# A graph layer on one core: the scores of the target nodes fetched by seven gathers at the start instead of sixteen small transfers per chunk

## The chip, the core and the metric

The kernel runs on one core of a Trainium2 chip. The metric is the device time of one execution in microseconds. It was 2013.24 us before (median of 3 runs, 2013.04 to 2013.96). A change of about 0.2%, 4 us, is what such measurements can tell from none.

## The reference

A graph layer with attention on edges: 12500 nodes, 200000 edges sorted by target (`dst`), 64 features, two heads. Each edge has a score per head, made of a part of its own (`el`, from the source node and the edge's features) and a part of its target node (`er`, two numbers per node). The scores pass a softmax over the edges of a target, and the weighted edges are summed per target; a batch norm, a relu and the residual end it.

```python
h = jnp.maximum(_layernorm(x), 0.0)
h_edge = ((h[src] + bond) @ W).reshape(-1, H, D)
el = jnp.einsum('ehd,hd->eh', h_edge, attn_l)
er = jnp.einsum('nhd,hd->nh', (h @ W).reshape(-1, H, D), attn_r)
s = el + er[dst]
s = jnp.where(s > 0, s, NEG_SLOPE * s)
ex = jnp.exp(s - segment_max(s, dst)[dst])
alpha = ex / segment_sum(ex, dst)[dst]
ft = segment_sum(h_edge * alpha[..., None], dst)   # then mean of heads, batch norm, relu
return x + y                                       # y: what that gives
```

## The kernel before

**Tiling.** The edges are cut into 49 chunks (NCH) of 4096 (CHUNK), a chunk into 16 groups (CG) of 256 edges (GROUP), a group into two tiles of 128 rows. As the edges are sorted by target, the targets of one group lie in a window of 32 nodes (WIN) that begins at the group's base node.

**Head.** DVE, ACT and PE normalise all nodes and write two tables to memory: `h_tab` (64 features and two scores of each node as a source) and `er_tab` (two scores of each node as a target, L462 to L464). Chunks 0 and 1 (RAW = 2) don't wait for `h_tab`: POOL gathers raw rows of `x` for them, 64 gathers, and DVE normalises these by itself.

**Loop.** From chunk 2 on POOL gathers rows of `h_tab`, 32 gathers of 128 rows a chunk (27 in the last), all at L576. A gather of quarter k of chunk c waits until the buffer two chunks earlier is free (`e_ok`), and some gathers wait for a step of an earlier chunk to keep a pace (`keep_step`). For each quarter DVE copies the source scores out of the landed rows (L1008) and adds the turned edge features (L1011, `make_e`). PE collects a chunk's scores in one bank: `bond_scores`, `near_scores`, `far_scores` (L845). ACT copies them out (L699), DVE takes maxima (L1235 to L1264), ACT the exponential, PE turns it, DVE multiplies it with a one-hot of the targets (L1288), PE sums the edges (L908) and DVE adds the sums to `acc` (L1316). For the next chunk DVE then runs `make_near` and, once quarter 1 has landed, `penalties` (L1131 to L1142). Of finished nodes, blocks of the output are divided on the way (`z_block`, L1195 to L1201).

**The target scores.** For chunk c, SP's `load_own` (L469) reads the 16 base nodes out of `offs` into registers and issues 16 transfers of 256 bytes, the `er` run of each group's window, into `er_run[:, c % 2]`. `offs` is made by DVE at L1158. PE turns the 16 runs by eight small products with columns of the identity (`own_turn`, L829) into PSUM, `own_ps`. DVE's L1154 in `make_near` multiplies these with the mask `own` into `er_st`, the weights of `near_scores` (L837).

**Order.** A second path for edges that are not sorted so is in the code and does not run here. The program's order on each engine is written by hand; engines wait for each other by semaphores. SP's loop is `load_bond(c)`, `load_own(c)`, `load_dst(c)`, and `load_dst` waits until the scores of the previous chunk have been added (L443). PE's order in the head is `turn(1, k)`, `own_turn(0)`, `near_scores(0)`; in `chunk(c)` it calls `own_turn(c + 1)` behind the wait on `open_exp`. DVE's order in the head ends with `make_e(1, k)`, `make_near(0)`, and then chunk 0. POOL's order is the 64 gathers of raw rows, a wait on `src_in` and `htab_in`, and the 1499 gathers of table rows.

Of the kernel before, what the change touches and what calls it, by code (L numbers as in the profile page):

```python
# [4 lines left out]
N, E, F, H = 12500, 200000, 64, 2  # L5
# [8 lines left out]
RAW = 2  # L14
LEAD = 6
CHUNK = CG * GROUP
NCH = -(-E // CHUNK)
NGR = -(-E // GROUP)
NGP = NCH * CG
# [5 lines left out]
assert FULL + 1 == NGR  # L25
FH = F + H
NB4 = 4
EPAD = NGP * GROUP
NACC = N + WIN
NP_, NB = 125, 100  # L30
# [22 lines left out]
    return max(0, min(c - LAG + 1 + 2 * (c == NCH - 1), ZIN))  # L53


def gnn_kernel(nc, x, src, dst, ea, w_l, gb_l, src_l, dst_l, dst_pad, dst_n, dst_r, base_l, base_q, ea_t, out):
    f32, i32, u8 = mybir.dt.float32, mybir.dt.int32, mybir.dt.uint8
    ALU, ACT, AX = mybir.AluOpType, mybir.ActivationFunctionType, mybir.AxisListType

# [4 lines left out]
    with ExitStack() as ctx:  # L64
        def sb(name, shape, dt=f32):
            return ctx.enter_context(nc.sbuf_tensor(name, shape, dt))

        def sem(name):
            return ctx.enter_context(nc.semaphore(name))
# [23 lines left out]
        srcI = sb("srcI", [P, NCH, EPP, CG], i32)  # L93
        rel_i = sb("rel_i", [P, NCH, EPP, CG], i32)
        rel = rel_i[:, :, :, :].bitcast(f32)
        er_run = sb("er_run", [CG, 2, WIN, H])
        er_st = sb("er_st", [P, NB4, H, CG])
        own = sb("own", [P, NB4, CG])
        elh = sb("elh", [P, 2, EPP, H, CG])
        offs = sb("offs", [P, CG], i32)  # L100
        raw_mv = sb("raw_mv", [P, 2, EPP, CG])
        ident = sb("ident", [P, P])
        ones = sb("ones", [P, P])
# [121 lines left out]
        tgt = p_m[:, 128:128 + NCH * NB4]  # L225
        iota = p_m[:, 512 - WIN:512]
        sL = p_r[0:R2, 0:GROUP]
        own_ps = p_m[:, 336:336 + H * NB4].rearrange("p (h b) -> p h b", h=H)
        odd_ps = p_r[:, 0:1]
        ln_m, ln_r = p_r[:, 0:NB], p_r[:, NB:2 * NB]  # L230
        wb_ps = p_q[:, 0:H * F]
# [20 lines left out]
        gat_in = [[sem(f"gat_in{q}_{k}") for k in range(NQ)] for q in range(2)]  # L252
        htab_in = sem("htab_in")
        ertab_in = sem("ertab_in")
        offs_in = sem("offs_in")
        offs_ok = sem("offs_ok")
        own_in = [sem(f"own_in{i}") for i in range(2)]
        own_turned = sem("own_turned")
        xres_in = sem("xres_in")
        out_in = sem("out_in")  # L260
# [112 lines left out]
            return [(j, g) for g in range(k * GQ, (k + 1) * GQ) for j in range(EPP)  # L373
                    if (c * CG + g) * GROUP + j * P < E]

        def far_regs(c, o0, o1, last, which):

            return nc.values_load_multi_w_load_instructions(
                offs[c:c + 1, o0:o1], engines=[which], min_val=0, max_val=last,
                skip_runtime_bounds_check_because="src and dst hold numbers of nodes")[1]  # L380

        er_bytes = er_tab.bitcast(u8)

        def gathers_upto(c, k):
            return sum(len(tiles_of(i, k)) for i in range(c % 2, c + 1, 2))

# [40 lines left out]
        def _(sp):  # L427
# [26 lines left out]
                             bass.AP(base_q.tensor, a * NCH * NB4, [[0, WIN], [1, NCH * NB4]])).then_inc(base_in, 16)  # L454
            sp.dma_start(rel_i[:, :], dst_l[:, :]).then_inc(dst_in, 16)
            load_dst(0)
            sp.dma_start(offs[0:NCH, 0:CG], base_l.rearrange("(c g) -> c g", g=CG)).then_inc(offs_in, 16)
            load_bond(1)

            sp.wait_ge(er_ok, 1)  # L460
# [5 lines left out]
            for p0, p1 in zip(PS, PS[1:]):  # L466
                sp.dma_start(h_tab.rearrange("(p b) f -> p b f", b=NB)[p0:p1], hrow[p0:p1]).then_inc(htab_in, 16)

            def load_own(c):  # L469

                if c >= 2:
                    sp.wait_ge(own_turned, c - 1)
                for g, n0 in enumerate(far_regs(c, 0, CG, N * H * 4, ENG.SP)):
                    sp.dma_start(er_run[g:g + 1, c % 2, :, :].rearrange("o n h -> o (n h)").bitcast(u8),
                                 er_bytes[bass.ds(n0, WIN * H * 4)].rearrange("(o n) -> o n", o=1)).then_inc(own_in[c % 2], 16)

            sp.wait_ge(ertab_in, 48)
            sp.wait_ge(offs_ok, 1)
            load_own(0)
            for c in range(1, NCH):  # L480
                if c >= 2:
                    load_bond(c)
                load_own(c)
                load_dst(c)

            sp.wait_ge(sums_made, 2 * (NCH - 1))
# [30 lines left out]
        def _(pool):  # L517
# [51 lines left out]
            def gather(c, k):  # L569
                q = c % 2  # L570
                if c >= 2:
                    pool.wait_ge(e_ok, NQ * (c - 2) + k + 1)
                for n, (j, g) in enumerate(tiles_of(c, k), EPP * GQ * k):
                    keep_step(c, n)
                    row = gat[q][:, j, g, 0:F] if c < RAW else gat[q][:, j, g, :]
                    pool.indirect_dma_start(out=row, out_offset=None, in_=x if c < RAW else h_tab,  # L576
                                            in_offset=bass.IndirectOffsetOnAxis(ap=srcI[:, c, j, g:g + 1], axis=0)
                                            ).then_inc(gat_in[q][k], 16)
# [3 lines left out]
                gather(0, k)  # L582
            for k in range(NQ):
                gather(1, k)
            pool.wait_ge(src_in, 16)
            pool.wait_ge(htab_in, 32)
            for c in range(RAW, NCH):
# [31 lines left out]
        def _(act):  # L619
# [102 lines left out]
                        act.wait_ge(last_read, 1)  # L722
                    z_keep(b, zT_made, zT_ok)

            act.wait_ge(offs_ok, 1)
            for c in range(NCH - 1):
                chunk(c)
            with if_flag(act, ENG.Activation):
# [23 lines left out]
        def _(pe):  # L752
# [68 lines left out]
                           start=(i == 0), stop=False, skip_group_check=True)  # L821
                m.then_inc(bond_scored, 1)

            def own_turn(c):

                pe.wait_ge(own_in[c % 2], 16 * CG * (c // 2 + 1))
                for a in range(CG // NB4):
                    for hd in range(H):
                        m = mm(own_ps[a * WIN:(a + 1) * WIN, hd, :], er_run[:, c % 2, :, hd], ident[0:CG, a * NB4:(a + 1) * NB4],  # L829
                               start=True, stop=True)  # L830
                m.then_inc(own_turned, 1)

            def near_scores(c):
# [24 lines left out]

            for k in range(NQ):
                turn(1, k)  # L860
            own_turn(0)
            near_scores(0)

            def chunk(c):

                new_z = range(z_upto(c - 1), z_upto(c)) if c >= LAG else range(0)
                if c == NCH - 1:
                    pe.wait_ge(sums_added, 2 * c)
                    z_block(NZ - 4, z_made, zT_ok)
                    z_turn(NZ - 5, z_ok, zT_made)  # L870
                far_scores(c)
                for b in z_seen(c) if c < NCH - 1 else [NZ - 4]:
                    z_turn(b, z_ok, zT_made)
                if c == NCH - 1:
                    pe.wait_ge(e_ok, NQ * c + NQ - 1)
                    z_block(NZ - 3, z_made, zT_ok)
                    z_block(NZ - 2, z_made, zT_ok)
                if RAW <= c + 1 < NCH:
                    turn(c + 1, 0)
                if c < NCH - 1:  # L880
                    for b in new_z:
                        pe.wait_ge(sums_added, 2 * c)
                        z_block(b, z_made, zT_ok)
                if RAW <= c + 1 < NCH:
                    turn(c + 1, 1)
                pe.wait_ge(open_exp, c + 1)
                if c + 1 < NCH:
                    own_turn(c + 1)
                mm(fb_ps, ones[0:1, 0:F1], fexp[:, :], start=True, stop=True).then_inc(open_all, 1)
                pe.wait_ge(p_ok, c + 1)  # L890
                for j in range(EPP):
                    m = nc.tensor.transpose(p_e[:, :, j, :], pT[:, j * P:(j + 1) * P], ident[0:R2, 0:R2])  # L892
                m.then_inc(p_turned, 1)
                if RAW <= c + 1 < NCH:
                    turn(c + 1, 2)
                if c == NCH - 1:
                    z_turn(NZ - 3, z_ok, zT_made)
                    pe.wait_ge(zT_ok, NZ - 3)
                pe.wait_ge(e_ok, NQ * (c + 1))
                for i, (g0, g1) in enumerate(sums_of(c)):  # L900
                    if g0 == 0 or c == NCH - 1:
                        pe.wait_ge(scaled_ok, c + 1 + i)
                    if c and g0 % 8 == 0:
                        pe.wait_ge(sums_added, 2 * (c - 1) + g0 // 8 + 1)
                    for g in range(g0, g1):
                        bank, w0 = sum_home(c, g)
                        for j in range(EPP):
                            m = mm(bank[0:F1, w0:w0 + H * WIN], edge[c % 2][:, j, g, :],  # L908
                                   scaled[:, j * CG + g, :, :].rearrange("p h w -> p (h w)"),
                                   start=(j == 0), stop=(j == EPP - 1))  # L910
                    m.then_inc(sums_made, 1)
                if RAW <= c + 1 < NCH:
                    turn(c + 1, 3)
                if c + 1 < NCH:
                    bond_scores(c + 1)
                    near_scores(c + 1)
# [49 lines left out]
        def _(dve):  # L966
# [180 lines left out]

            def make_near(c):

                dve.wait_ge(own_turned, c + 1)  # L1150
                dve.wait_ge(near_in, 16 * (c + 1))
                also(v.tensor_tensor(ohT, ohT_i[:, :, :], view(tgt[:, c * NB4:(c + 1) * NB4], [[1, NB4], [0, GROUP]]),  # L1152
                                     ALU.is_equal))
                v.tensor_tensor(er_st[:, :, :, :], view(own_ps, [[1, NB4], [NB4, H], [0, CG]]),  # L1154
                                view(own[:, :, :], [[CG, NB4], [0, H], [1, CG]]), ALU.mult).then_inc(near_ok, 1)

            dve.wait_ge(offs_in, 16)
            step(v.tensor_scalar(offs[0:NCH, 0:CG], offs[0:NCH, 0:CG], float(N), float(H * 4), ALU.min, ALU.mult))  # L1158
            signal(offs_ok)
            dve.wait_ge(odd_sum, 1)  # L1160
            step(v.tensor_scalar(flag_n[:, 0:1], odd_ps[BP:BP + 1], 0.0, None, ALU.is_gt))

# [16 lines left out]
            scored(1)  # L1179
            for k in range(NQ):  # L1180
                make_e(1, k)
            make_near(0)
            dve.wait_ge(ident_ok, 1)
            step(v.tensor_tensor(fold[:, 0, :].rearrange("p (r f) -> p r f", r=NR), view(ident[:, :], [[0, NR], [1, F]]),
# [297 lines left out]
```

## Time and profile before

| | us |
|---|---|
| median of 3 runs | 2013.24 |
| profiled execution, its own time | 2014.32 |
| its span, first to last instruction | 2012.5 |
| POOL busy | 1490.4 (74%) |
| DVE busy | 1067.0 (53%) |
| PE busy | 977.5 (49%) |
| ACT busy | 120.6 (6%) |
| granted TensorE clock, mean | 0.68 of full |

Busy shares are means over the whole span; where the time is set is read from the chain of work that ended last, and from the order of time on the engine that this chain runs through. "Issue" in a chain or a wait is time in which an engine waited for nothing that the profile shows. A time such as 83.93 is counted from the start of the span.

### The profile page before, as it was taken

Reading aid. Unit: us, or ns where it says so; the run is one execution under the profiler, and the core shown is the slowest. Engines: PE = TensorE matmul, PEld = TensorE weight load, DVE = VectorE, ACT = ScalarE, POOL = GpSimd, SP = SyncE. Lnnn points to the kernel's source line nnn. Section 1 sums busy time; section 2 is a strip of 40 time slices with the busy share of each in tenths; the row PEclk is TensorE's granted clock in tenths of the full one; section 3 lists DMA queues with packets and bytes.
Section 4 is the critical chain, followed back from the end, with each engine's and each line's share of the span. In section 5 each row is a group of like instructions: output and inputs, shape, how many; then the busy total and the mean of one; then the engine's idle time right before and its main releaser. Section 6 shows DMA issues by size and latency. Waiting matters only on the chain.

```text
span 2012.5 us, 22337 instructions
## 1 busy us (share of the span) xinstructions
PE 977.5 (49%) x6924; PEld 746.7 (37%) x6924; DVE 1067.0 (53%) x3131; ACT 120.6 (6%) x243; POOL 1490.4 (74%) x1573
## 2 busy tenths in 40 slices
PE   2547545444544554445444544454445444544455
PEld 2435334333433343334333333343334333433345
DVE  7888554445444544554455445544554455435555
ACT  2420000000000000000000000000000000000002
POOL 7777777777777777777777777777777777777771
PEclk9867766666666676666666776677667766766677
DMA  7333322322232223222322232223222322232225
GB/s 202 93 92 92 92 60 60 90 61 60 60 87 65 60 60 91 60 60 60 89 62 59 60 91 60 59 60 91 61 60 60 92 59 60 60 91 60 60 39 133
DMA packets 72398, 149.35 MB, mean 74 GB/s; under 512 B 29854, under 2 KB 32712, under 8 KB 65752
## 3 DMA queue, kind: packets, MB, share of 16 engines
q0 software_dynamic: 50016, 52.85, 15.1%
q1 hardware_dynamic: 21146, 91.29, 13.3%
q10 hardware_dynamic: 1112, 3.73, 0.8%
q8 instruction: 56, 0.92, 0.2%
q14 instruction: 68, 0.56, 0.1%
HBM read 141.16 MB, written 6.60 MB: 73 GB/s over the span
## 4 chain that ended last, share of the span: by engine, by line
POOL 71%; issue 23%; PE 2%; DVE 2%; DMA 1%; ACT 0%; ACTq 0%; SPq 0%; DVEq 0%; POOLq 0%
POOL work L576 71%; PE p_s L790 1%; DMA acc<-in_x 1%; PE pt L779 0%; DMA h_tab<-acc 0%; DVE acc L1051 0%; DVE acc L1049 0%; PE po L908 0%; PE pt L960 0%; DVE acc L1058 0%; DMA work<-h_tab,srcI 0%; PE po L960 0%; DVE work L1035 0%; PE p_r L960 0%; PE pt L908 0%
## 5 line engine op out<-in xcount | busy, mean ns | idle before, releaser
L576 POOL DMA_INDIRECT work<-h_tab,srcI x1499 | 1425.6, 951 | 457.3 <-issue 457.3
L1008 DVE COPY elh<-work 128x16 f32<-128x16 f32 x196 | 39.4, 201 | 802.6 <-DMA work<-h_tab,srcI 802.5
L845 PE MATMUL p_s<-ident,elh 128*32 128x128 f32 x196 | 50.2, 409 | 586.4 <-DVE elh L1008 586.4
L908 PE MATMUL po<-scaled,work 128*65 128x64 f32 x3104 | 292.3, 281 | 57.1 <-issue 54.1
L908 PEld LDWEIGHTS po<-scaled,work 128*65 128x65 f32 x3104 | 286.9, 197 | 74.9 <-issue 74.1
L811 PE MATMUL pt<-ident,work 128*128 128x128 f32 x784 | 187.8, 387 | 146.9 <-DVE work L1011 146.8
L845 PEld LDWEIGHTS p_s<-ident,elh 128*32 128x32 f32 x196 | 25.9, 155 | 612.2 <-DVE elh L1008 607.8
L811 PEld LDWEIGHTS pt<-ident,work 128*128 128x128 f32 x784 | 137.8, 207 | 160.4 <-DVE work L1011 159.7
L820 PE MATMUL p_s<-work,wpair 128*32 128x256 f32 x784 | 182.7, 387 | 1.6 <-DVEq L982 1.6
L1316 DVE TENSOR_TENSOR acc<-acc,po 65x64 f32 x776 | 168.5, 217 | 27.9 <-PE po L908 1.4
L1011 DVE TENSOR_TENSOR work<-work,pt 128x512 f32<-128x512 f32 x196 | 132.9, 678 | 0.7 <-PE pt L811 0.6
L820 PEld LDWEIGHTS p_s<-work,wpair 128*32 128x32 f32 x784 | 83.6, 112 | 85.6 <-issue 13.0
L1288 DVE TENSOR_TENSOR scaled<-onehot,p_m 128x2048 f32<-128x2048 f32 x48 | 109.3, 2278 | 1.6 <-PE p_m L892 1.6
L699 ACT ACTIVATE s_raw<-p_s 32x256 f32<-32x256 f32 x49 | 18.3, 373 | 1452.9 <-PE p_s L845 1452.9
L837 PE MATMUL p_s<-ohT_i,er_st 128*32 128x256 f32 x392 | 94.3, 384 | 1.8 <-DVE er_st L1154 1.8
L762 PEld LDWEIGHTS p_q<-wz,acc 65*125 65x125 f32 x376 | 83.2, 324 | 0.5 <-issue 0.5
L762 PE MATMUL p_q<-wz,acc 65*125 65x65 f32 x376 | 82.6, 399 | 0.0
L576 POOL DMA_INDIRECT work<-in_x,srcI x64 | 63.7, 995 | 20.8 <-issue 18.9
L829 PE MATMUL p_m<-ident,er_run 16*32 16x4 f32 x784 | 20.2, 194 | 87.2 <-ACT fexp L705 87.2
L837 PEld LDWEIGHTS p_s<-ohT_i,er_st 128*32 128x32 f32 x392 | 43.5, 111 | 44.0 <-DVE er_st L1154 1.9
L1145 DVE TENSOR_TENSOR onehot<-p_m,rel_i 128x1024 f32<-128x1024 f32 x49 | 59.6, 1216 | 0.0
L1152 DVE TENSOR_TENSOR ohT_i<-ohT_i,p_m 128x1024 f32<-128x1024 int32 x49 | 59.3, 1210 | 0.0
(189 smaller groups left out, 917.1 us busy)
## 6 DMA issues: line engine op xcount, KB each, us to landing
work<-in_ea_t SPq DMA_DIRECT2D x49, 1024.0 KB
ohT_i<-in_dst_n SPq DMA_DIRECT2D x49, 512.0 KB, 3.6
work<-h_tab,srcI POOLq DMA_INDIRECT x1499, 2.5
er_run<-er_tab SPq DMA_DIRECT2D x784, 0.2 KB
h_tab<-acc SPq DMA_DIRECT2D x1, 2887.5 KB
work<-in_x SPq DMA_DIRECT2D x1, 2800.0 KB
out<-work SPq DMA_DIRECT2D x5, 448.0 KB
acc<-in_x ACTq DMA_DIRECT2D x3, 672.0 KB
```

Source lines behind the costliest of these rows:

```text
L576: pool.indirect_dma_start(out=row, out_offset=None, in_=x if c < RAW else h_tab, in_offset=bass.IndirectOffsetOnAxis(ap=srcI[:, c, j, g:g ...
L762: m = mm(z_bank(b)[0:NP_, c0:c0 + F1], view(acc[0:F1, hd, 0:1], [[NR, NP_]], b * ZBL + r), wz[:, hd, :], start=True, stop=True)
L811: m = nc.tensor.transpose(pt[n % 2][:, (j * 2 + i) * P:(j * 2 + i + 1) * P], bt[c % 2][:, 2 * k + i, j * P:(j + 1) * P], ident[:, :])
L820: m = mm(sT_ps, wpair[:, i, :, :].rearrange("p h g -> p (h g)"), bt[c % 2][:, i, :], start=(i == 0), stop=False, skip_group_check=True)
L837: m = mm(sT_ps, er_st[:, b, :, :].rearrange("p h g -> p (h g)"), ohT[:, b, :], start=False, stop=False, skip_group_check=True)
L845: m = mm(sT_ps[:, j * P:(j + 1) * P], elh[:, c % 2, j, :, :].rearrange("p h g -> p (h g)"), ident[:, :], start=False, stop=True, skip_grou ...
L908: m = mm(bank[0:F1, w0:w0 + H * WIN], edge[c % 2][:, j, g, :], scaled[:, j * CG + g, :, :].rearrange("p h w -> p (h w)"), start=(j == 0), ...
L1011: v.tensor_tensor(edge[q][:, :, GQ * k:GQ * (k + 1), 0:F], part_h[:, :, :, 0:F], pt[k % 2][:, :].rearrange("p (j g f) -> p j g f", j=EPP, ...
L1145: step(v.tensor_tensor(onehot[:, :, :], view(iota, [[0, CT], [1, WIN]]), view(rel[:, c], [[1, CT], [0, WIN]]), ALU.is_equal))
L1152: also(v.tensor_tensor(ohT, ohT_i[:, :, :], view(tgt[:, c * NB4:(c + 1) * NB4], [[1, NB4], [0, GROUP]]), ALU.is_equal))
L1288: v.tensor_tensor(scaled[:, :, :, :], view(onehot[:, :, :], [[WIN, CT], [0, H], [1, WIN]]), view(p_m[:, 0:H * CT], [[1, CT], [CT, H], [0, ...
L1316: added = v.tensor_tensor(at, at, bank[0:F1, w0:w0 + H * WIN].rearrange("p (h w) -> p h w", h=H), ALU.add)
```

## The change

`load_own`, `offs` and DVE's L1158 go. A list of base nodes, 128 by 7 (`er_idx`), is loaded by SP in the place of `offs`. Behind the 64 gathers of raw rows POOL waits for this list and for `er_tab`, and issues seven gathers with 256 bytes per row, one row for each of the 784 groups (six of 128 rows and one of 16). PE turns all of them at once in the head into a bank of PSUM, `po[0]`, by 56 products (8 chunks at a time, 4 quarters, 2 heads); DVE copies this to SBUF, `er_all`, by two copies ahead of `make_near(0)`. In the loop `own_turn` and its waits are gone, and DVE's multiplication in `make_near` reads `er_all` instead of `own_ps`.

```diff
-        own_ps = p_m[:, 336:336 + H * NB4].rearrange("p (h b) -> p h b", h=H)
...
-            sp.dma_start(offs[0:NCH, 0:CG], base_l.rearrange("(c g) -> c g", g=CG)).then_inc(offs_in, 16)
+            sp.dma_start(er_idx[:, :], base_o).then_inc(er_idx_in, 16)
...
-            def load_own(c):
-
-                if c >= 2:
-                    sp.wait_ge(own_turned, c - 1)
-                for g, n0 in enumerate(far_regs(c, 0, CG, N * H * 4, ENG.SP)):
-                    sp.dma_start(er_run[g:g + 1, c % 2, :, :].rearrange("o n h -> o (n h)").bitcast(u8),
-                                 er_bytes[bass.ds(n0, WIN * H * 4)].rearrange("(o n) -> o n", o=1)).then_inc(own_in[c % 2], 16)
-
-            sp.wait_ge(ertab_in, 48)
-            sp.wait_ge(offs_ok, 1)
-            load_own(0)
             for c in range(1, NCH):
                 if c >= 2:
                     load_bond(c)
-                load_own(c)
                 load_dst(c)
...
+            pool.wait_ge(er_idx_in, 16)
+            pool.wait_ge(ertab_in, 48)
+            er_runs = er_tab.rearrange("(n o) -> n o", o=1)
+            for q in range(NOG):
+                n = min(P, NGP - q * P)
+                pool.indirect_dma_start(out=er_run[0:n, q].rearrange("p n h -> p (n h)"), out_offset=None, in_=er_runs,
+                                        in_offset=bass.IndirectOffsetOnAxis(ap=er_idx[0:n, q:q + 1], axis=0)
+                                        ).then_inc(own_in, 16)
             pool.wait_ge(src_in, 16)
             pool.wait_ge(htab_in, 32)
...
-            act.wait_ge(offs_ok, 1)
...
+            def own_turn():
+
+                pe.wait_ge(own_in, 16 * NOG)
+                for q in range(NOG):
+                    n, cs = min(P, NGP - q * P), min(OC, NCH - q * OC)
+                    for a in range(CG // NB4):
+                        for hd in range(H):
+                            c0 = q * OWC + hd * OC * NB4
+                            m = mm(po[0][a * WIN:(a + 1) * WIN, c0:c0 + cs * NB4], er_run[0:n, q, :, hd],
+                                   view(ident[0:n, :], [[CG, cs], [1, NB4]], a * NB4), start=True, stop=True)
                 m.then_inc(own_turned, 1)
...
-            own_turn(0)
+            own_turn()
             near_scores(0)
...
-                if c + 1 < NCH:
-                    own_turn(c + 1)
...
-                dve.wait_ge(own_turned, c + 1)
                 dve.wait_ge(near_in, 16 * (c + 1))
...
-                v.tensor_tensor(er_st[:, :, :, :], view(own_ps, [[1, NB4], [NB4, H], [0, CG]]),
+                v.tensor_tensor(er_st[:, :, :, :], view(er_all[:, :], [[1, NB4], [OC * NB4, H], [0, CG]], c // OC * OWC + c % OC * NB4),
...
-            dve.wait_ge(offs_in, 16)
-            step(v.tensor_scalar(offs[0:NCH, 0:CG], offs[0:NCH, 0:CG], float(N), float(H * 4), ALU.min, ALU.mult))
-            signal(offs_ok)
...
+            dve.wait_ge(own_turned, 1)
+            whole = NCH // OC
+            step(v.tensor_copy(er_all[:, 0:whole * OWC], po[0][:, 0:whole * OWC]))
+            step(v.tensor_copy(view(er_all[:, :], [[OC * NB4, H], [1, NCH % OC * NB4]], whole * OWC),
+                               view(po[0][:, :], [[OC * NB4, H], [1, NCH % OC * NB4]], whole * OWC)))
             make_near(0)
```

Here OC = 8 chunks share one gather, NOG = 7 and OWC = 64 columns per gather.

## Rows read from the trace of the kernel before

**Rows 1.** The page's busy us, share of the span, instructions, by engine

```profile
PE 977.5 (49%) x6924; PEld 746.7 (37%) x6924; DVE 1067.0 (53%) x3131; ACT 120.6 (6%) x243; POOL 1490.4 (74%) x1573
```

**Rows 2.** The page's chain that ended last, shares of the span

```profile
POOL 71%; issue 23%; PE 2%; DVE 2%; DMA 1%; ACT 0%; ACTq 0%; SPq 0%; DVEq 0%; POOLq 0%
```

**Rows 3.** The page's groups: busy us, mean ns, idle before, releaser

```profile
L576 POOL DMA_INDIRECT work<-h_tab,srcI x1499 | 1425.6, 951 | 457.3 <-issue 457.3
```

**Rows 4.** Line 576: duration ns min/median/max, first and last start us

```profile
L576 POOL DMA_INDIRECT work<-h_tab,srcI x1499: 940/945/1140, 87.1 to 1968.5; - x188
L576 POOL DMA_INDIRECT work<-in_x,srcI x64: 940/945/2528, 3.6 to 83.9; - x64
```

**Rows 5.** Waits of POOL: us in total, times, longest us

```profile
POOL work L576 <- issue: 476.2, 1561, 0.6
```

**Rows 6.** POOL in time order, 83–90 us: start, us, instruction, idle before

```profile
83.93 2.53 POOL L576 DMA_INDIRECT work<-in_x,srcI  x1 [0.30 <-issue]
87.10 0.94 POOL L576 DMA_INDIRECT work<-h_tab,srcI  x1 [0.65 <-issue]
88.35 0.95 POOL L576 DMA_INDIRECT work<-h_tab,srcI  x1 [0.30 <-issue]
```

**Rows 7.** SP's queue in time order, at 71 us

```profile
71.24 0.77 SPq L462 DMA_DIRECT2D er_tab<-acc  x2
```

**Rows 8.** Waits of SP's queue

```profile
SPq L444 <- PE p_s L837: 1441.5, 48, 36.6
```

**Rows 9.** DVE in time order, 83 to 87 us

```profile
83.85 1.78 DVE L1126 TENSOR_TENSOR rel_i<-rel_i,acc 128x1568 f32<-128x1568 int32 x1
85.67 0.17 DVE L1158 TENSOR_SCALAR offs<-offs 49x16 int32<-49x16 int32 x1
85.99 0.17 DVE L1161 TENSOR_SCALAR flag_n<-p_r 1x1 f32<-1x1 f32 x1
```

**Rows 10.** DVE in time order, 70 to 123 us

```profile
70.39 0.37 DVE L1119 COPY acc<-p_s 125x200 f32<-125x200 f32 x1
...
116.08 1.21 DVE L1152 TENSOR_TENSOR ohT_i<-ohT_i,p_m 128x1024 f32<-128x1024 int32 x1
...
122.53 0.42 DVE L1235 SCALAR_TENSOR_TENSOR p_r<-s_raw 32x256 f32<-32x256 f32 x1 [2.84 <-ACT s_raw L699]
```

**Rows 11.** PE in time order, 113 to 138 us

```profile
115.37 0.41 PE L829 MATMUL p_m<-ident,er_run 16*32 16x4 f32 x16
...
120.96 1.06 PE L845 MATMUL p_s<-ident,elh 128*32 128x128 f32 x4
...
131.64 6.12 PE L908 MATMUL po<-scaled,work 128*65 128x64 f32 x64 [2.47 <-DVE scaled L1288]
```

**Rows 12.** POOL in time order, four gathers between 132 and 312 us

```profile
132.17 0.94 POOL L576 DMA_INDIRECT work<-h_tab,srcI  x1 [0.30 <-issue]
...
290.36 0.95 POOL L576 DMA_INDIRECT work<-h_tab,srcI  x1 [0.30 <-issue]
...
302.93 0.94 POOL L576 DMA_INDIRECT work<-h_tab,srcI  x1 [0.30 <-issue]
...
310.44 1.08 POOL L576 DMA_INDIRECT work<-h_tab,srcI  x1 [0.30 <-issue]
```

**Rows 13.** DVE in time order, 290 to 312 us

```profile
290.69 0.29 DVE L1201 TENSOR_TENSOR zn<-zw 125x128 f32<-125x128 f32 x1
...
303.10 0.28 DVE L1154 TENSOR_TENSOR er_st<-p_m,own 128x128 f32<-128x128 f32 x1
...
309.21 0.19 DVE L1008 COPY elh<-work 128x16 f32<-128x16 f32 x1 [5.62 <-DMA work<-h_tab,srcI]
...
310.62 0.33 DVE L1134 TENSOR_SCALAR pen_first<-drow_i 32x256 f32<-32x256 f32 x1
310.88 0.33 DVE L1135 TENSOR_SCALAR pen_last<-drow_i 32x256 f32<-32x256 f32 x1
```

**Rows 14.** The chain in time order, behind the last gather

```profile
1968.45 2.79 DMA work<-h_tab,srcI
```

More of the change, by code:

```diff
@@ L16 @@
 CHUNK = CG * GROUP
+OC = P // CG
 NCH = -(-E // CHUNK)
@@ L27 @@
 NB4 = 4
+NOG = -(-NCH // OC)
+OWC = H * OC * NB4
 EPAD = NGP * GROUP
@@ L53, in z_upto, with gnn_kernel @@
     return max(0, min(c - LAG + 1 + 2 * (c == NCH - 1), ZIN))
-def gnn_kernel(nc, x, src, dst, ea, w_l, gb_l, src_l, dst_l, dst_pad, dst_n, dst_r, base_l, base_q, ea_t, out):
+def gnn_kernel(nc, x, src, dst, ea, w_l, gb_l, src_l, dst_l, dst_pad, dst_n, dst_r, base_l, base_q, base_o, ea_t, out):
     f32, i32, u8 = mybir.dt.float32, mybir.dt.int32, mybir.dt.uint8
@@ L95, in gnn_kernel @@
         rel = rel_i[:, :, :, :].bitcast(f32)
-        er_run = sb("er_run", [CG, 2, WIN, H])
+        er_run = sb("er_run", [P, NOG, WIN, H])
+        er_idx = sb("er_idx", [P, NOG], i32)
+        er_all = sb("er_all", [P, NOG * OWC])
         er_st = sb("er_st", [P, NB4, H, CG])
@@ L99, in gnn_kernel @@
         elh = sb("elh", [P, 2, EPP, H, CG])
-        offs = sb("offs", [P, CG], i32)
         raw_mv = sb("raw_mv", [P, 2, EPP, CG])
@@ L254, in gnn_kernel @@
         ertab_in = sem("ertab_in")
-        offs_in = sem("offs_in")
-        offs_ok = sem("offs_ok")
-        own_in = [sem(f"own_in{i}") for i in range(2)]
+        er_idx_in = sem("er_idx_in")
+        own_in = sem("own_in")
         own_turned = sem("own_turned")
@@ L374, in tiles_of @@
                     if (c * CG + g) * GROUP + j * P < E]
[L376 to L382, printed above, removed]
         def gathers_upto(c, k):
@@ L822, in bond_scores @@
                 m.then_inc(bond_scored, 1)
[L824 to L830, printed above, removed]
+            def own_turn():
[7 more added lines that the diff above has]
+                                   view(ident[0:n, :], [[CG, cs], [1, NB4]], a * NB4), start=True, stop=True)
                 m.then_inc(own_turned, 1)
@@ L1469 @@
     lay["base_q"] = dst_p[1:1 + EPAD:GROUP].reshape(NCH, CG // NB4, NB4).transpose(1, 0, 2)
+    base_p = _np.full(NOG * P, N, _np.int32)
+    base_p[:NGP] = lay["base_l"]
+    lay["base_o"] = base_p.reshape(NOG, P).T * H
     lay["ea_t"] = ea_p.reshape(NCH, CG // 2, 2, GROUP, F).transpose(0, 2, 4, 1, 3).reshape(NCH, P, CG // 2, GROUP)
```

## The prediction

> **What bounds the kernel now.** I read the busy shares first, then the chain of work that ended last, then the groups by line, and only then the order of time in the stretches that the change touches. The busy shares leave POOL (GpSimd) far ahead: 1490.4 of 2012.5 us, PE and DVE near half [rows 1]. The reader is to see in the chain that this is no average over unlike stages: POOL's work and its "issue" together are 94% of the chain from start to end [rows 2]. All of that work is one line, the gather at L576, 64 rows-of-x gathers and 1499 table gathers [rows 3, 4]. The median gather takes 0.945 us, of either kind [rows 4]; between two of them POOL is idle 476.2 / 1561 = 0.305 us, put down to issue and to nothing else [rows 5]. So one gather costs 1.25 us, 1563 of them 1954 us, and POOL never waits for another engine once it has begun. DVE on the other side waits for gathers: it follows POOL. What sits on POOL's queue is paid in full; what leaves SP, PE or DVE is not.
>
> Two small terms complete POOL's account. Table gathers have a mean of 951 ns against the median of 945 [rows 3, 4]: 1499 x 0.006 = 9.0 us of hold-ups in all. One of them shows what they are: the gather at 310.44 took 1.08 us [rows 12] while DVE ran L1134 and L1135 [rows 13]; this repeats about once a chunk. And behind the last gather (1968.45) lie some 43 us of tail [rows 14], in which nothing of the change stands.
>
> **The change, part by part.** The sum is made against the profiled execution: span 2012.5, its own time 2014.32, thus 1.82 us around the span. The median of the runs, 2013.24, lies 1.08 below the profiled time; I shift the result by the same.
>
> **SP's work, removed.** 49 x 16 = 784 small transfers, their register loads and the wait on own_turned leave SP's loop; the offs load is replaced by the er_idx load at the same place in the queue. SP spends 1441.5 us waiting at L444 for the scores of the chunk [rows 8], with load_own(c) ahead of that wait and long issued. Worth 0. Do these transfers slow the gathers by sharing DMA engines? The 64 raw gathers run before the first of them and have the same median, 0.945 [rows 4]. Worth 0 again.
>
> **PE's and DVE's work, moved.** 48 small turns leave the loop; there PE waits for ACT anyway. In the head, own_turn now issues 7 x 4 x 2 = 56 products, which the trace counts as two instructions each, 112. The old own_turn(0) starts at 115.37, 16 instructions of 4 columns in 0.41 us; nearer in size are the 64 of L908 (65 weights, 64 columns) in 6.12 us [rows 11]. So 112 take between 112 x 0.026 = 2.9 and 112 x 0.096 = 10.7 us; with 32 columns I take 6, between the two. DVE reaches make_near(0) at 116.08 [rows 10], so it waits some 5 us and then runs two copies out of PSUM, 0.75 us for 392 columns by a 200-column copy of 0.37 [rows 10]. Queued behind DVE's wait are make_near(0) and chunk 0; behind PE's wait on own_in near_scores(0). own_in itself is no delay: seven gathers from about 86.8 on end near 95.5, and a gather lands some 2.8 us after its start [rows 14], well before 115. What covers the 6.5 us lost is POOL's lead: the first of its pacing waits that DVE can reach is scores_ok for the fifth gather of chunk 3, which is satisfied before L1235 at 122.53 and which POOL reaches at 132.17 [rows 10, 12], 9.6 us later; with POOL itself later by 8.7, 18 us are left. Worth 0; if the cover were gone, it would cost what exceeds 18 us.
>
> **POOL's seven gathers, added.** They stand between gather 64 and the first table gather. Is there idle time for them? POOL ends gather 64 at 86.46 and starts the next at 87.10, a gap of 0.65 instead of 0.30, "issue" again and not the table's write [rows 6]. er_tab is sent at 71.24 [rows 7], 15 us earlier, so ertab_in holds nobody up either. So they lie in full on the path: 7 x (0.945 + 0.305) = 8.75 us. Their rows of 256 bytes are as long as those of the raw gathers. The seventh has 16 rows only; the trace has no gather of fewer than 128, and its price lies between the bare gap (0.3) and 1.25: I take the nearest row, 1.25, and keep -0.8 for the range. Two more waits ahead of the first: between 0 and 0.35, the excess of the one gap that has several waits in it; I take 0.2. All 1499 table gathers are queued behind these, and through them everything else.
>
> **What moves with DVE's L1158.** Gather 64 (83.93, 2.53 us, 1.58 above the median) ends only after DVE's L1126, L1158 and L1161 have run [rows 6, 9]. Without L1158, L1161 comes about 0.3 us earlier: -0.3, between -0.5 and 0. On the seven new gathers a hold-up like that of 310.44, +0.14, is possible once or twice while penalties(0) runs; I take 0 and keep +0.3.
>
> **er_st's input, changed.** In each of 49 chunks DVE's L1154 (0.28 us) now reads er_all in SBUF instead of PSUM, so it has two SBUF inputs. The nearest row is zn at L1201: two SBUF inputs, 0.29 us, at 290.69, 0.33 us after the start of a gather that took 0.95 [rows 12, 13]. er_st stands at 303.10, 0.17 us after the start of its gather, which took 0.94 with the PSUM input [rows 12, 13]. I take 0. The other end is the hold-up by L1134 and L1135, 1.08 - 0.945 = 0.135 us a chunk, 6.6 us over 49. The Trainium skill (SBUF — State Buffer, Who interferes with whom) speaks against this edit: a VectorE instruction with two SBUF inputs contends with a GpSimd instruction that reads SBUF, as a gather reads its list. By that rule, if each er_st held POOL for its whole length, the sum would be 49 x 0.28 = 13.7 us higher; the row of zn disagrees.
>
> **Sum:** 8.75 + 0.2 - 0.3 = +8.65 us on POOL's path, span 2021.2, median 2012.5 + 8.65 + 1.82 - 1.08 = **2021.9 us**.
>
> **The rivals.** *er_st holds POOL* (slower still). It decides if a gather cannot go on while er_st runs at its place, 0.17 to 0.45 us into it. For it: L1134 and L1135 do hold one. Against it: zn does not, at nearly that place. By the 0.135 us: 2021.9 + 6.6 = 2028.5; by its whole length 2035.6, which is what the rule of the Trainium skill's page SBUF — State Buffer named above would give.
>
> *The head stalls POOL* (slower still). If the 112 instructions of own_turn pass as slowly as the four of L845, 1.06 / 4 = 0.265 each [rows 11], they take 29.7 us; DVE is then about 30 us later, scores_ok comes at 152 while POOL arrives at 141: 11 us, 2033. It decides from 18 us on, that is 0.16 us each. Against it: L908 with more columns needs 0.096.
>
> *The hold-ups go* (not slower). L1134 and L1135 hit a gather because they follow L1008 at 309.21, which starts when a gather has landed [rows 13]. If the new order shifts DVE against POOL by some 0.2 us in each chunk, the 9.0 us of hold-ups could vanish: 2021.9 - 9.0 = 2012.9, no change. It decides from a shift at which L1134 and L1135 no longer cover the same part of a gather. Against it: the landing sets both, and nothing between L1008 and L1134 is changed.
>
> *The seven gathers are not seven ordinary ones.* The table is viewed as rows of one number and 64 are taken for each index. If each number were fetched by itself, a gather would cost up to 64 x 0.945 = 60 us, seven 423: 2436. In the other direction, if one cost below 4 / 7 = 0.57 us with its gap, the loss would be under 0.2%; nothing in the trace is that short.
>
> **How the numbers follow.** 0.2%, about what a measurement of this kernel can tell from no change, is 4 us: slower means above 2017.3. Chances: the forecast 0.78; er_st holds POOL 0.07; the head stalls 0.03; single numbers fetched 0.01; the hold-ups go 0.09, of which 0.07 within 0.2% and 0.02 faster with some luck in the tail; short gathers 0.02 within 0.2%. So slower 0.89, same 0.09, faster 0.02. The forecast's own range: below, the short seventh gather (-0.8), no cost of waits (-0.2), the last of L1161 (-0.2) and 1 us of tail, 2019.7; above, waits (+0.15), hold-ups (+0.3), a little more per new gather and 1 us of tail, about 2024. To hold 8 in 10 I widen it to 2019.0 and, for a partly holding er_st, to 2027.0.
>
> **What would show it.** In the profile after: seven gathers of about 0.945 us between 86 and 96, the first table gather near 95.6 instead of 87.10, POOL's gaps still all "issue" at 0.305, the last gather near 1977, a table-gather mean of still 951, PE's own_turn in the head 3 to 11 us long, L444 still SP's wait. A mean of 954 or more would speak for er_st, a POOL wait on ACT's L699 around 140 for the stalled head, a mean of 945 for the hold-ups that go. The forecast is wrong if POOL's order of gathers gets another spacing for a cause that I don't see.

## The result and the profile after

| | before | after |
|---|---|---|
| median of 9 runs, us | 2013.96 (2012.90 to 2015.44) | 2020.85 (2019.58 to 2022.57) |
| ratio to before, 95% interval | | 1.0033 (1.0023 to 1.0044) |
| span of the profiled execution, us | 2012.5 | 2016.9 |

The change costs 6.9 us by the medians, 4.6 to 8.9 by the interval: slower, as forecast (+8.65), and inside the range. By the medians the size is 1.8 us off. The interval holds 8.65 as well, so the times alone can't show that anything is missing; the place of the gathers in the profile can, and the rest of this text is about that.

The profiled execution after took 2018.74 us, less than any of the nine timed runs, so its span shows only +4.4: the first table gather starts 6.95 later, the stretch from the first to the last table gather is 1.83 shorter, and the tail behind it 0.75 shorter. In this profile a gather that nothing holds takes 943.5 ns, in the one before 945.2 (means of all gathers under 955 ns, worked out from the trace), among the raw gathers at the start as well; 1499 x 1.64 ns = 2.5 us. The ten profiles of this text show two such levels: 945.2 to 945.8 in before, no_gathers and before_plus7, 943.5 to 943.6 in the other seven, the two of the changed kernel among them. Whether the level goes with the kernel or with the single execution is open; if with the kernel, the change gives these 2.5 us back in the loop for a cause that no run shows. So places are read in the profile, and totals from the medians.

The busy times, the chain, the groups of the gather and SP's and POOL's waits on the page and in the waits view of the changed kernel, in the order of [rows 1 to 3, 5, 8]:

```profile
PE 964.4 (48%) x6252; PEld 734.0 (36%) x6252; DVE 1068.0 (53%) x3132; ACT 120.4 (6%) x243; POOL 1493.7 (74%) x1580
```

```profile
POOL 70%; issue 23%; DVE 4%; PE 2%; DMA 1%; ACT 0%; ACTq 0%; DVEq 0%; POOLq 0%
...
L558 POOL DMA_INDIRECT work<-h_tab,srcI x1499 | 1423.9, 950 | 456.9 <-issue 456.5
```

```profile
POOL work L558 <- issue: 475.4, 1560, 0.3
POOL er_run L572 <- issue: 2.1, 7, 0.3
```

```profile
SPq L438 <- PE p_s L829: 1793.9, 48, 50.0
```

POOL and its issue are still 93% of the chain. SP has lost its 784 transfers and waits longer at the same place; nothing follows from it. The table gather's mean is 950 ns against 951.

POOL in order of time around the seven gathers (start, duration, instruction, idle before), to be laid beside [rows 6]:

```profile
82.45 0.95 POOL L558 DMA_INDIRECT work<-in_x,srcI  x1 [0.31 <-issue]
83.70 0.94 POOL L558 DMA_INDIRECT work<-in_x,srcI  x1 [0.30 <-issue]
84.95 1.39 POOL L572 DMA_INDIRECT er_run<-er_tab,er_idx  x1 [0.30 <-issue]
86.65 0.94 POOL L572 DMA_INDIRECT er_run<-er_tab,er_idx  x1 [0.30 <-issue]
87.89 0.94 POOL L572 DMA_INDIRECT er_run<-er_tab,er_idx  x1 [0.30 <-issue]
89.14 0.94 POOL L572 DMA_INDIRECT er_run<-er_tab,er_idx  x1 [0.30 <-issue]
90.39 0.94 POOL L572 DMA_INDIRECT er_run<-er_tab,er_idx  x1 [0.30 <-issue]
91.64 0.95 POOL L572 DMA_INDIRECT er_run<-er_tab,er_idx  x1 [0.31 <-issue]
92.89 0.86 POOL L572 DMA_INDIRECT er_run<-er_tab,er_idx  x1 [0.30 <-issue]
94.05 0.96 POOL L558 DMA_INDIRECT work<-h_tab,srcI  x1 [0.30 <-issue]
```

The seven cost 9.10 us with their gaps, 0.45 of it a hold-up of the first. But the first table gather moves only from 87.10 to 94.05, by 6.95. Gather 64 took 2.53 us before and takes 0.94 now; it leaves POOL free at 84.95, and yet the kernel before did not reach its next gather until 87.10. Those 2.15 us are the discrepancy: 9.10 - 2.15 = 6.95. The question for the experiments is what would have happened at 84.95 without the seven gathers.

The line of DVE behind the 0.45, and behind the free gather 64:

```profile
83.71 1.82 DVE L1116 TENSOR_TENSOR rel_i<-rel_i,acc 128x1568 f32<-128x1568 int32 x1
```

It is L1126 of the kernel before. It starts 0.01 us after gather 64 (83.70) and is still running when the first of the seven starts (84.95).

The other account is the head of PE and DVE (start, duration, idle before):

```profile
115.09 1.97 PE L821 MATMUL po<-ident,er_run 128*32 128x32 f32 x112
```

```profile
117.31 0.56 DVE L1170 COPY er_all<-po 128x384 f32<-128x384 f32 x1 [1.43 <-PE po L821]
117.90 0.17 DVE L1171 COPY er_all<-po 128x8 f32<-128x8 f32 x1
...
124.04 0.43 DVE L1226 SCALAR_TENSOR_TENSOR p_r<-s_raw 32x256 f32<-32x256 f32 x1 [2.44 <-ACT s_raw L689]
```

The 112 instructions take 1.97 us, DVE waits 1.43 for them, and chunk 0 starts 1.5 us later than in [rows 10]. POOL's longest wait of the gathers that follow, 0.3 us, shows that none of this reached it.

### The profile page after: what moved, and what is told of

Its sections match the earlier page's. It is cut to its first block, busy times and chain, and to the rows that moved or that the text cites. A ratio compares the mean times of both kernels' runs of the same rounds, so it can differ in the third digit from the quotient of the medians.

```text
span 2016.9 us, 19286 instructions
## 1 busy us (share of the span) xinstructions
PE 964.4 (48%) x6252; PEld 734.0 (36%) x6252; DVE 1068.0 (53%) x3132; ACT 120.4 (6%) x243; POOL 1493.7 (74%) x1580
## 3 DMA queue, kind: packets, MB, share of 16 engines
q0 software_dynamic: 50240, 53.05, 15.3%
## 4 chain that ended last, share of the span: by engine, by line
POOL 70%; issue 23%; DVE 4%; PE 2%; DMA 1%; ACT 0%; ACTq 0%; DVEq 0%; POOLq 0%
POOL work L558 70%; PE p_s L779 1%; DMA acc<-in_x 1%; PE pt L768 0%; DVE work L1033 0%; DVE scaled L1031 0%; DVE acc L1041 0%; DVE acc L1039 0%; DVE work L1025 0%; PE po L898 0%; PE pt L950 0%; DVE acc L1048 0%; DMA work<-h_tab,srcI 0%; DVE work L1001 0%; PE po L950 0%
## 5 line engine op out<-in xcount | busy, mean ns | idle before, releaser
L882 PE MATMUL p_m<-ident,pT 32*128 32x32 f32 x98 | 20.5, 300 | 95.0 <-ACT pT L699 95.0
L879 PE MATMUL p_m<-fexp,ones 1*65 1x2 f32 x98 | 18.2, 253 | 87.1 <-ACT fexp L695 87.0
L1135 DVE TENSOR_TENSOR onehot<-p_m,rel_i 128x1024 f32<-128x1024 f32 x49 | 59.6, 1216 | 0.0
```

The costliest lines, as they stand in the source:

```text
L1135: step(v.tensor_tensor(onehot[:, :, :], view(iota, [[0, CT], [1, WIN]]), view(rel[:, c], [[1, CT], [0, WIN]]), ALU.is_equal))
```

## The experiments

Each stands against the kernel before on the same chip, whose median was 2010.07 us for before_plus7, no_gathers, behind_table and fourteen and 2010.53 for the others; microseconds behind a ratio are that ratio of this median, if the medians aren't named. Two theories are tested first. **A:** POOL would have waited for the write of `h_tab` until about 87 in any case; the wait shows as "issue", in the kernel before it was hidden by the hold-up of gather 64, and the first of the seven gathers fill it. **B:** the seven cost their full 8.75 us on the path, and the missing transfers of SP give 1.8 us back in the loop.

**before_plus7.** The kernel before, with the seven gathers added.

```diff
...
+            sp.dma_start(er_idx[:, :], base_o).then_inc(er_idx_in, 16)
...
+            pool.wait_ge(er_idx_in, 16)
+            pool.wait_ge(ertab_in, 48)
+            ...
+            for q in range(7):
+                ...
+                pool.indirect_dma_start(out=er_two[0:n, q]..., in_=er_runs, in_offset=...er_idx...).then_inc(two_in, 16)
             pool.wait_ge(src_in, 16)
             pool.wait_ge(htab_in, 32)
...
```

> The kernel before, with all its small transfers of SP, plus the seven gathers at the place where the change has them, into a tile that nobody reads. Theory A (POOL would have waited for the write of h_tab anyway, and the first of the seven gathers fill that wait): as the change, +6.9 us against before, with the first table gather no longer behind a gap of 0.65. Theory B (the seven cost their full 8.75 us and the absence of SP's 784 transfers gives some 1.8 us back in the loop): +8.7 us, as nothing is given back here.

Measured: 1.0037 (1.0023 to 1.0051), +7.4 us. The total lies between the two theories and its interval, 4.6 to 10.3, holds both. The place:

```profile
83.95 0.94 POOL L583 DMA_INDIRECT work<-in_x,srcI  x1 [0.30 <-DVE work L1026]
85.20 0.95 POOL L597 DMA_INDIRECT er_two<-er_tab,er_idx  x1 [0.31 <-issue]
...
94.48 0.96 POOL L583 DMA_INDIRECT work<-h_tab,srcI  x1 [0.30 <-issue]
```

The first table gather is 7.4 us later than in [rows 6], with SP's transfers all in place; here too the seven start at 85.2 and not at 87. As a price of the seven this number isn't clean: in this execution the last recorded increment of `htab_in`, the semaphore of the write of `h_tab`, came at 88.95, 2.6 us later than in the kernel before (86.35), and two of the seven were held.

**no_gathers.** The changed kernel without the seven gathers; `er_run` is zeroed, so the target nodes' part of the scores is left out.

```diff
-            pool.wait_ge(er_idx_in, 16)
-            pool.wait_ge(ertab_in, 48)
-            ...
-            for q in range(NOG):
-                ... pool.indirect_dma_start(out=er_run[0:n, q]...)
...
-                pe.wait_ge(own_in, 16 * NOG)
...
+            step(v.memset(er_run[:, :, :, :], 0.0))
```

> The changed kernel without the seven gathers: er_run is zeroed once by DVE instead, so the target nodes' part of the scores is left out; all else is as in the change (no transfers of SP, er_st out of SBUF). Theory A: 0 us against before (within 1 us), the first table gather at 86.5 to 87.2 us whatever the end of the last raw gather. Theory B: -1.8 us against before, with a mean table gather below 951 ns.

Measured: 0.9997 (0.9988 to 1.0006), 0.6 us less, between 2.4 less and 1.2 more. POOL, in order of time, and the group of its table gathers:

```profile
83.54 0.95 POOL L558 DMA_INDIRECT work<-in_x,srcI  x1 [0.30 <-issue]
87.15 1.26 POOL L558 DMA_INDIRECT work<-h_tab,srcI  x1 [2.66 <-issue]
```

```profile
L558 POOL DMA_INDIRECT work<-h_tab,srcI x1499 | 1425.1, 951 | 459.4 <-issue 459.4
```

This is theory A in two lines. With the raw gathers done at 84.49, POOL stands still for 2.66 us, and the first table gather starts at 87.15, where it started before. The waits in front of it are those on the list of sources, which had landed at 6.3 us, and on `h_tab`; the profile calls it "issue". The times of the semaphores in the traces show which it was. The last recorded increment of `htab_in` came at 86.35 in the kernel before, 86.40 here and 86.34 in before_shift below, and the first table gather started 0.75 us after it each time. (It takes 1.26 here because DVE's L1150 was running when it started, from 86.96 to 87.59.) The gathers of the loop have the mean of before, 951 ns, without SP's transfers, and the stretch from the first to the last table gather is 1880.9 us against 1881.3: nothing is given back there, against B. All of the change but its seven gathers is thus worth nothing that can be measured.

The same semaphore prices the wait in the change itself. In the profile after, its last increment came at 86.02, 0.33 earlier than before, so without the seven the first table gather would have started at about 86.77 (an estimate, with the 0.75). Of the 2.15 us, then, 1.82 are the filled wait and 0.33 a head that ran earlier in this execution; the seven cost 9.10 - 1.82 = 7.28 us at this place.

**behind_table and behind_again.** The seven gathers behind the wait on `h_tab`, the second time beside the changed kernel itself (**change_again**).

```diff
...
+            pool.wait_ge(src_in, 16)
+            pool.wait_ge(htab_in, 32)
             pool.wait_ge(er_idx_in, 16)
             pool.wait_ge(ertab_in, 48)
             ...
-            pool.wait_ge(src_in, 16)
-            pool.wait_ge(htab_in, 32)
...
```

> The changed kernel with the seven gathers behind POOL's wait on h_tab instead of ahead of it, so that they cannot fill it. Theory A: +8.7 us against before, 1.8 more than the change; the first of the seven starts at 86.5 to 87.2. Theory B: +6.9 us as the change, since the place plays no part.

> The seven gathers behind POOL's wait on h_tab once more, now on the same chip as the changed kernel. Theory A: some 2 us slower than change_again at the first table gather (about 96 us instead of 94), +8.7 us against before as a whole. Theory B (the place plays no part): as change_again in both.

> The changed kernel as it is, beside the next run on the same chip. Theory A (the first gathers fill POOL's wait for h_tab): +6.9 us against before. The first table gather at about 94 us.

Measured: behind_table 1.0037 (1.0023 to 1.0050); behind_again 1.0035 (1.0021 to 1.0049), median 2018.61; change_again 1.0032 (1.0021 to 1.0044), median 2017.35. In total the two orders can't be told apart: 1.3 us between the medians, with intervals that overlap. A's +8.7 missed for both by the ratios (+7.4 and +7.0); the intervals, 4.6 to 10.1 and 4.2 to 9.9, hold A's number and B's. At the place they can. POOL in behind_table, then in behind_again:

```profile
83.21 0.94 POOL L558 DMA_INDIRECT work<-in_x,srcI  x1 [0.30 <-issue]
87.42 0.95 POOL L574 DMA_INDIRECT er_run<-er_tab,er_idx  x1 [3.27 <-issue]
...
96.08 0.96 POOL L558 DMA_INDIRECT work<-h_tab,srcI  x1 [0.30 <-issue]
```

```profile
83.45 0.94 POOL L558 DMA_INDIRECT work<-in_x,srcI  x1 [0.30 <-issue]
86.52 1.03 POOL L574 DMA_INDIRECT er_run<-er_tab,er_idx  x1 [2.13 <-issue]
...
95.26 0.96 POOL L558 DMA_INDIRECT work<-h_tab,srcI  x1 [0.30 <-issue]
```

Put behind the wait, the seven leave POOL idle for 3.27 and 2.13 us; the first of them starts at 87.42 and 86.52, 0.74 and 0.73 after the last increment of `htab_in`, and the first table gather at 96.08 and 95.26 instead of 94.05 (the change) and 93.88 (change_again). Theory A had 2 us for this; the pair on one chip shows 1.4: about 1.8 of filled wait, less 0.36, as in the change the first of the seven is held by DVE for 0.45 and here for 0.09.

**fourteen.** Each gather issued twice, the second time into another tile.

> The changed kernel with each of the seven gathers issued twice, the second time into a tile that nobody reads. It prices a gather by itself: 8.75 us more than the change, so +15.6 us against before, by either theory (theory A: the wait was filled by the first two, so none of the second seven is hidden).

Measured: 1.0076 (1.0062 to 1.0089), +15.3 us (+14.3 by the medians). The second seven start at 94.19 and the first table gather at 102.86: 8.66 us on the path, none of it hidden. A gather's price of 1.25 us holds, also for this table; the one of 16 rows takes 0.86 instead of 0.94.

**er_six.** The second question is the hold-ups. The prediction compared er_st with zn (L1201) and laid the hold-up of the gather at 310.44 on L1134 and L1135. The trace of before shows something else, if one looks at what DVE does when that gather starts:

```profile
310.28 0.42 DVE L1132 TENSOR_TENSOR pen<-drow_i 32x257 f32<-32x257 f32 x1
```

L1132, the comparison that makes `pen` out of two SBUF inputs, ran from 310.28 to 310.70. **Theory C** says that a gather that starts while such an instruction runs waits for its end, and a gather already begun does not; **D** is the prediction's reading.

```diff
...
+                if c:
+                    dve.wait_ge(done[0], done[1])
+                for i in range(5):
+                    also(v.tensor_tensor(er_more[:, i], view(er_all[:, :], ...), view(own[:, :, :], ...), ALU.mult))
                 v.tensor_tensor(er_st[:, :, :, :], view(er_all[:, :], ...), ..., ALU.mult).then_inc(near_ok, 1)
```

> The changed kernel with er_st's product computed six times in a row, five of them into a tile that nobody reads, so that an instruction of DVE with two SBUF inputs runs without a break for about 1.3 us in each chunk and is in progress when a gather starts. DVE has this time to spare. Theory C (a gather that starts while such an instruction runs waits until that has ended, and er_st goes free in the change only because it starts after its gather has begun): one more gather per chunk held by 0.1 to 0.25 us, +5 to +12 us against the change, +12 to +19 against before. Theory D (such an instruction with plain operands never holds a gather): 0 against the change, +6.9 against before.

Measured: 1.0044 (1.0030 to 1.0058), +9.1 us by the medians against change_again's 6.8 (2017.35 to 2010.53): 2.3 us for 1 us of DVE work per chunk that DVE has to spare, with overlapping intervals again, so the total decides nothing. In the traces the stretch from the first to the last table gather is 1.6 us longer than in change_again (1880.3 against 1878.6). The first table gather stands 1.4 later too, at 95.32, but for another reason:

```profile
83.85 2.51 POOL L559 DMA_INDIRECT work<-in_x,srcI  x1 [0.30 <-issue]
```

Gather 64 was held again here, as it started 0.09 us after DVE's addition (83.76) and not before it. This hold-up covered the wait for `h_tab` as in the kernel before, and the seven behind it filled only 0.3 us. How much the seven cost at this place thus hangs on 0.1 us in the head, and 7.28 is what it was in the profile after, not a constant. DVE and POOL in order of time in the loop, er_st as the change has it first:

```profile
309.91 0.95 POOL L558 DMA_INDIRECT work<-h_tab,srcI  x1 [0.30 <-issue]
310.22 0.28 DVE L1143 TENSOR_TENSOR er_st<-er_all,own 128x128 f32<-128x128 f32 x1
```

```profile
351.92 1.10 DVE L1147 TENSOR_TENSOR er_more<-er_all,own 128x128 f32<-128x128 f32 x5
352.83 1.01 POOL L559 DMA_INDIRECT work<-h_tab,srcI  x1 [0.30 <-issue]
```

In the change er_st starts 0.31 us after its gather has begun, and that gather takes 0.95. In er_six one of the copies is running at 352.83 when a gather starts, and that gather takes 1.01. By the trace 49 gathers start over such a copy and 34 of them are held, by 0.06 us on average: 34 x 0.06 = 2.0 us. The mechanism is C's, the size is below C's 0.1 to 0.25 us per gather and +5 to +12 in all, since the copy that is in progress is soon done.

The trace of before holds a larger sample. 41 gathers start over L1132, and all 41 are held, by 0.135 us on average, 5.5 of the 8.8 us of hold-ups among the table gathers (the time above the unheld mean in those of 955 ns or more); 2.6 more come over L1261, again two SBUF inputs. 94 gathers start over L1288, which reads one of its two inputs from PSUM, with up to 2.0 us of it still to run, and none of them is held.

**before_shift.** If L1132 is the holder, moving it by 0.35 us in the kernel before must free the gathers.

```diff
...
                 step(v.tensor_copy(drow, drow_i[:, :]))
+                if c:
+                    also(v.tensor_copy(spare[:, :], sL))
                 also(v.tensor_tensor(pen[:, :], drow[:, 1:GROUP + 2], drow[:, 0:GROUP + 1], ALU.not_equal))
...
```

> The kernel before with one more DVE instruction in each chunk: a copy of sL (PSUM) into a tile that nobody reads, between the cast of drow_i and the comparison that makes pen. It moves pen's comparison and all behind it by about 0.35 us against POOL's gathers. Theory C (the gather at 310.44 was held by pen's comparison, L1132, which was running when it started): the hold-up of 0.135 us in 41 chunks goes, -5.5 us against before, a mean table gather of about 947 ns. Theory D (L1134 and L1135 held it, as the prediction said): L1134 moves into the part of the gather in which L1135 stood, and the hold-up stays or grows: 0 to +3 us.

Measured: 0.9971 (0.9960 to 0.9982), median 2004.52 against 2010.53, 6.0 us less. POOL's and DVE's rows at the place of [rows 12, 13], the end of the raw gathers, and the group of the table gathers:

```profile
309.64 0.41 DVE L1134 COPY spare<-p_r 32x256 f32<-32x256 f32 x1
309.80 0.94 POOL L577 DMA_INDIRECT work<-h_tab,srcI  x1 [0.30 <-issue]
309.99 0.41 DVE L1135 TENSOR_TENSOR pen<-drow_i 32x257 f32<-32x257 f32 x1
310.32 0.53 DVE L1137 TENSOR_SCALAR pen_first<-drow_i 32x256 f32<-32x256 f32 x1
310.78 0.33 DVE L1138 TENSOR_SCALAR pen_last<-drow_i 32x256 f32<-32x256 f32 x1
```

```profile
83.86 0.94 POOL L577 DMA_INDIRECT work<-in_x,srcI  x1 [0.30 <-issue]
87.09 0.94 POOL L577 DMA_INDIRECT work<-h_tab,srcI  x1 [2.29 <-issue]
```

```profile
L577 POOL DMA_INDIRECT work<-h_tab,srcI x1499 | 1417.1, 945 | 458.9 <-issue 458.9
```

The copy out of PSUM now runs while the gather starts at 309.80, and it takes 0.94. Pen's comparison comes 0.19 us after the start, and pen_first (here L1137) runs from 0.52 us after the start to past the end, both without effect, against D, which had L1134 do harm 0.18 us into its gather. Only two gathers of this trace start over the comparison, in its last 0.05 us, and neither is held; the hold-ups among the table gathers fall from 8.8 to 2.6 us, close to the 6.0 of the medians. The mean of a table gather falls from 951 to 945 ns; 1.6 of these 6 ns are the lower level of the gathers that nothing holds. One added instruction that does nothing makes this kernel faster than both; the change on top of it was not tried. The second fence is theory A once more, in the order of the kernel before: gather 64 was not held here (it started at 83.86, DVE's addition at 83.99), POOL waited 2.29 us, and the first table gather started at 87.09, as in [rows 6] at 87.10.

## Why the prediction was right, and where it was not

**What bounds the kernel: right.** POOL's gathers are the chain, SP, PE and DVE follow, apart from the one wait on `h_tab` below. The removal of 784 transfers is worth 0 (no_gathers), and the moved work of PE and DVE stayed under POOL's lead.

**The price of seven gathers: right.** 8.75 forecast, 8.66 where nothing disturbs them (fourteen). The seventh is slightly cheaper (0.86), as the lower bound allowed.

**"So they lie in full on the path": wrong, and this is the term that was missed.** The prediction read the gap of 0.65 after gather 64 as "issue again and not the table's write". It was the table's write: without the seven, the first table gather starts at 87.1 whether gather 64 is held to 86.46 (before) or not (no_gathers, before_shift), 0.75 us after the write's last increment. So POOL did wait once after it had begun. In the profile after, the seven fill 1.82 us of this wait; with the 0.45 of hold-up on the first they cost 7.28 by the place, where the sum had 8.65. The medians, +6.9 and in change_again +6.8, agree with this and don't exclude 8.65. That the time still fell inside the range is luck in part: its lower end was made of a cheaper seventh gather, the two waits, L1161, the tail and a widening, and no term of it stood for this wait.

**Gather 64 and L1158: wrong in the same place.** The prediction expected -0.3 from L1161. L1126's hold-up of 1.58 left gather 64 altogether, as that gather now starts at 83.70, 0.01 us before the two-input addition and not 0.08 behind it as in [rows 6, 9]; it fell on the first of the seven with 0.45. In the kernel before it had cost nothing, since it lay inside the wait. The missing L1158 plays no part in this: er_six lacks it too, and there gather 64 was held.

**Two waits ahead of the first gather, 0.2: the value was too high**, the gap is 0.30 as any other. The excess of 0.35 from which it was bounded belonged to the table's write.

**own_turn, 6 us, bounds 2.9 and 10.7: mis-sized.** It took 1.97, below the lower bound. Nothing depended on it: POOL's waits in the loop stayed at 0.3 us.

**er_st, 0: right in value, with a wrong reason.** No gather is held by it in the change, but not because two SBUF inputs do no harm: it starts after its gather has begun, by 0.17 us or more in all 49 chunks, as zn did at 290.69, and er_six shows what happens otherwise. The sentence of the prediction that the row of zn disagrees with the rule of the Trainium skill (SBUF — State Buffer, Who interferes with whom) does not hold: zn starts 0.33 us into a gather, and cannot show it. er_six and before_shift agree with that rule, which also says that the order of issue decides who waits: 34 gathers held by 0.06 us in the one, and in the other none by the comparison, which held 41 before.

**The rivals.** The stalled head did not come (POOL's longest wait is 0.3 us). "The hold-ups go" had the right sum at stake, 9.0 us (8.8 by the trace), but named L1134 and L1135; the main holder was L1132, with 5.5 us of it, and the change did not shift it: hold-ups are 9.5 us in the profile after. Single numbers were not fetched one by one: a gather of 64 numbers per row took 0.94, and none was as short as the 0.57 that would have spoken for short gathers.

## What to carry to other kernels

On an engine that is the whole chain, a wait can hide under an instruction that happens to be late: before an idle time is called free of waits, ask when the thing waited for arrived, not what the gap is labelled. At its place, an added step costs its duration less the wait that it fills, so the same step is cheaper ahead of a wait than behind it (7.3 against 8.7 us here), even where the total time is too noisy to show it. And where one engine's instruction starts over another's, the moment of the start counts: moving a small instruction by a third of a microsecond took 6.0 us off, nearly as much as the whole change adds.

## What the runs showed of the hardware

In the trace of before, 85 of the 87 table gathers of 955 ns or more started while a DVE instruction was running. In before_shift DVE's comparison with two SBUF inputs started 0.19 us into a gather and cost nothing; in the kernel before the same comparison ran over the start of a gather and delayed it to 1.08 us. The delay is close to what DVE's instruction had left to run less 0.12 us: 0.135 with 0.26 left (L1132), 0.08 with 0.20 left (L1261), 1.58 with 1.71 left (L1126, gather 64). A running instruction with one input in PSUM (L1288) held none of 94. A gather of 16 rows costs POOL 0.86 us against 0.94 for 128, so the rows hardly count.

The 112 instructions of own_turn passed in 1.97 us, 18 ns each, where the 64 of L908 need 96 ns each [rows 11] and even the old own_turn with 4 columns 26. The granted clock was 0.60 of full in the stretch of own_turn, 0.62 in that of L908 and 0.50 in that of the old own_turn, so the clock doesn't make the difference between the first two. The products of own_turn write four different quarters of the output partitions, two in a row into each; whether that is the reason was not tried.
